# A graph attention kernel: the softmax bookkeeping of the first layer's chunk loop, turned by VectorE and run in one piece

**Trace summary.** The page is one execution under the profiler, slowest core; times in us unless marked ns, Lnnn a source line. Parts: engine busy times, 40 slices in busy tenths (PEclk is TensorE's granted clock), DMA queues, the critical chain, the costliest instruction groups (busy, mean ns, idle before and its releaser), DMA issues.

```text
span 2817.1 us, 30545 instructions
## 1 busy us (share of the span) xinstructions
PE 1715.6 (61%) x7573; PEld 1225.4 (43%) x7574; DVE 1537.2 (55%) x2384; ACT 406.0 (14%) x809; POOL 1656.5 (59%) x1791
## 2 busy tenths in 40 slices
PE   3834655554686437655655967777775556556555
PEld 1433434443455436444443445455553444444433
DVE  3245766766745776333334646676767533333368
ACT  0100000000021000000001444444442100000012
POOL 0072777777303806777772067777777777777710
PEclk8855777777797558686776987778887786777855
DMA  0363333333213633333332344445453333333311
GB/s 24 103 149 92 95 105 105 105 106 106 54 58 110 172 85 94 105 104 104 104 104 63 107 126 130 131 130 131 130 131 110 106 104 105 104 105 104 106 51 58
DMA packets 166453, 290.03 MB, mean 103 GB/s; under 512 B 37842, under 2 KB 113035, under 8 KB 166411
## 3 DMA queue, kind: packets, MB, share of 16 engines
q0 software_dynamic: 79872, 219.91, 27.6%
q1 hardware_dynamic: 86539, 69.66, 9.6%
HBM read 272.74 MB, written 16.68 MB: 103 GB/s over the span
## 4 chain that ended last, share of the span: by engine, by line
POOL 46%; issue 22%; PE 11%; DVE 10%; DMA 9%; SPq 1%; POOLq 1%; DVEq 0%; ACT 0%; ACTq 0%
POOL row_space L734 45%; DMA arena<-rows_block_dst 6%; PE ps L1023 2%; DVE arena L1948 2%; PE ps L809 2%; PE ps L1074 2%; DMA row_space<-tab_feat,index_slot 1%; DVE arena L1518 1%; PE ps L1118 1%; DVE arena L1941 1%; PE ps L1076 1%; DMA row_space<-tab_k,index_slot 1%; DVE arena L1748 1%; POOL index_slot L709 1%; PE ps L952 1%
## 5 line engine op out<-in xcount | busy, mean ns | idle before, releaser
L734 POOL DMA_INDIRECT row_space<-tab_feat,index_slot x832 | 834.2, 1003 | 374.5 <-issue 236.2
L928 PE MATMUL ps<-row_space,arena 128*128 128x257 f32 (+1 forms) x1664 | 574.9, 522 | 386.8 <-DVE row_space L1709 386.8
L928 PEld LDWEIGHTS ps<-row_space,arena 128*128 128x128 f32 x1664 | 440.8, 271 | 520.8 <-issue 422.7
L1708 DVE TENSOR_TENSOR row_space<-row_space,ps 128x2048 f32<-128x2048 f32 x104 | 237.8, 2287 | 577.3 <-DMA row_space<-tab_v,index_slot 301.1
L734 POOL DMA_INDIRECT row_space<-tab_v,index_slot x416 | 401.0, 964 | 123.8 <-issue 118.8
L734 POOL DMA_INDIRECT row_space<-tab_k,index_slot x416 | 394.0, 947 | 123.8 <-issue 116.7
L1023 PE MATMUL ps<-arena 128*128 128x265 f32 x832 | 253.2, 469 | 100.8 <-DVE arena L1952 53.0
L882 PE MATMUL ps<-row_space,arena 128*128 x832 | 277.9, 492 | 0.0
L709 POOL COPY index_slot<-src_i 128x16 int32 (+1 forms) x104 | 23.1, 222 | 405.0 <-SPq L425 404.7
L1023 PEld LDWEIGHTS ps<-arena 128*128 128x128 f32 x832 | 190.7, 235 | 152.6 <-issue 110.6
L1215 ACT COPY acc<-ps 128x265 f32<-128x265 f32 (+2 forms) x75 | 28.2, 376 | 1417.1 <-PE ps L928 916.3
(11 more groups left out here) (315 smaller groups left out, 2118.6 us busy)
## 6 DMA issues: line engine op xcount, KB each, us to landing
arena<-rows_block_dst SPq DMA_DIRECT2D x156, 128.0 KB
row_space<-tab_feat,index_slot POOLq DMA_INDIRECT x832
arena<-rows_src_low SPq DMA_DIRECT2D x52, 128.0 KB
arena<-rows_type SPq DMA_DIRECT2D x52, 128.0 KB
row_space<-tab_k,index_slot POOLq DMA_INDIRECT x416
row_space<-tab_v,index_slot POOLq DMA_INDIRECT x416
arena<-in_x_t SPq DMA_DIRECT2D x50, 128.0 KB, 2.2
tab_feat<-arena SPq DMA_DIRECT2D x25, 132.0 KB, 1.8
```

The lines of the kernel that those rows point to most:

```text
L734: nc.gpsimd.indirect_dma_start(wide_rows[:, s, g, 0:(D if n else WIDE)], None, table, bass.IndirectOffsetOnAxis(ap=index_slot[:, s, g:g + ...
L928: last = nc.tensor.matmul(ps[:, SUM_BANKS:2 * SUM_BANKS][:, bank, 0:width].rearrange("p a d -> p (a d)"), onehots_of[:, s, g, :], wide_row ...
L1708: vec.tensor_tensor(row, row, share.unsqueeze(3).broadcast_to([P, GROUP, heads, D // heads]), ALU.mult)
```

**Timings so far.**

| What | Before |
|---|---|
| median of three runs | 2816.07 us |
| the profiled execution's own time, and its span | 2818.92 us, 2817.1 us |
| first layer's sums: first VectorE instruction to last row of sums copied | about 267 to 787.7 us |
| one period (one chunk) of that loop, by the same gather in two periods | 41.02 us |
| one gather to the next on GpSimd, most of the time | 1.25 us (0.95 and 0.30 between) |
| VectorE, from the final scans to the end of the numerators (470.73 to 478.53) | 7.80 us |
| VectorE, the stitch (465.14 to 467.07) | 1.93 us |
| start: logits done, to first scan; scans done, to stitch; last short scan, to final scans | 0.85, 1.10, 1.29 us |
| end: last gather landed, to the last product of the stage | 740.8 to 787.3 us |

**Computes.**

```python
feat = (h @ fc_w.T).reshape(n, heads, out_feats)
el = jnp.sum(feat * attn_l, axis=-1)
er = jnp.sum(feat * attn_r, axis=-1)
e = jax.nn.leaky_relu(el[src] + er[dst], 0.2)
m = jax.ops.segment_max(e, dst, num_segments=n)
ex = jnp.exp(e - m[dst])
ssum = jax.ops.segment_sum(ex, dst, num_segments=n)
a = ex / ssum[dst]
rst = jax.ops.segment_sum(feat[src] * a[..., None], dst, num_segments=n)
```

**Modification.** VectorE turns the logits: two transposes in blocks of 32 x 32 and 16 copies of 32 x 64 elements that put the blocks in place in PSUM. It turns the lane ends with 8 transposes of one 32 x 32 block each and the carries with 8 more. TensorE keeps the turn back of the numerators and the factor product, and both move ahead of its fourth group. On VectorE the whole softmax of the next chunk, with the factor terms, runs in one piece between build 2 and build 3. The PSUM bank of the shares alternates between two, and TensorE's loop is unrolled by two.

```diff
@@ -245,8 +245,11 @@
         logits, tops, exp_in, exp_k, exp_out = v[2], v[3], v[4][:, 0:SPAN + 1], v[5][:, 0:SPAN + 1], v[6][:, 0:SPAN + 1]
         heads_top = logits
         gate0, gate1, from_left, from_right, before_row, after_row = (v[7][0:1, k * P:(k + 1) * P] for k in range(6))
+        turned = exp_in[:, 0:SPAN]
+        row_block, end_rows, carry_blocks = v[7][0:32], exp_k[0:32, 0:2 * P], exp_out[:, 0:64]
         tail_row = v[7][0:1, 6 * P:6 * P + H1 * (LANES + 1)].rearrange("p (h j) -> p h j", h=H1)
-        crossing, factor_rhs, factor, carry_cols = v[8], v[9], v[10], v[11]
+        crossing, factor_rhs, factor = v[8], v[9], v[10]
+        carry_cols = carry_blocks[:, 0:64:32]
         gaps = v[12].bitcast(BF16)[:, 0:CHUNKS * SPAN + 1]
         gate0_tab, gate1_tab, joint_tab, whole_tab = (
             v[13][0:1, k * CHUNKS * LANES:(k + 1) * CHUNKS * LANES] for k in range(4))
...
...
@@ -983,34 +986,16 @@
 
                 begin(pe, name, ["dve", "act"])
 
-                def transposed(c):
-                    pe.wait_ge(logits_made, c + 1)
-                    for x in range(2):
-                        last = nc.tensor.transpose(ps[:, TR_BANK, x * P:(x + 1) * P], logits[:, x:SPAN:2], ident[:])
-                    last.then_inc(logits_t, 1)
-
-                def lane_ends(c):
-                    pe.wait_ge(ends_made, c + 1)
-                    nc.tensor.matmul(ps[0:1, ROW_BANK, 0:P], heads_top[:, 0:1], ident[:], start=True, stop=True)
-                    nc.tensor.matmul(ps[0:1, ROW_BANK, P:2 * P], tops[:, SPAN - 1:SPAN], ident[:], start=True,
-                                     stop=True).then_inc(ends_t, 1)
-
-                def carries(c):
-                    pe.wait_ge(stitched, c + 1)
-                    nc.tensor.matmul(ps[:, ROW_BANK, 2 * P:2 * P + 1], before_row, ones[0:1, 0:1], start=True, stop=True)
-                    nc.tensor.matmul(ps[:, ROW_BANK, 2 * P + 1:2 * P + 2], after_row, ones[0:1, 0:1], start=True,
-                                     stop=True).then_inc(carried, 1)
-
-                def shares(c):
+                def shares(c, half):
                     pe.wait_ge(numer_made, c + 1)
-                    by_lane = ps[:, W_BANK, 0:SPAN].rearrange("p (j x h) -> p x h j", x=2, h=H1)
+                    by_lane = ps[:, W_BANKS[half], 0:SPAN].rearrange("p (j x h) -> p x h j", x=2, h=H1)
                     for x in range(2):
                         last = nc.tensor.transpose(by_lane[:, x], exp_out[:, x * P:(x + 1) * P], ident[:])
                     last.then_inc(shares_in, 1)
 
                 def factors(c):
                     pe.wait_ge(factor_in, c)
-                    nc.tensor.matmul(ps[:, ROW_BANK, 2 * P + 8:2 * P + 8 + H1], crossing, factor_rhs, start=True,
+                    nc.tensor.matmul(ps[:, TR_BANK, FACTOR_AT:FACTOR_AT + H1], crossing, factor_rhs, start=True,
                                      stop=True).then_inc(factor_made, 1)
 
                 def group_sums(c, s, banks, cleared):
@@ -1027,34 +1012,27 @@
                         if g % QUAD == QUAD - 1:
                             last.then_inc(sum_mm, 1)
 
-                def period(c, first, last):
+                def period(c, half, first, last):
                     banks, cleared = sum_banks(c, 0)
                     if not first:
 
                         pe.wait_ge(sum_mm, c * CHUNK_COUNT + CREDIT)
                     group_sums(c, 0, banks, cleared)
-                    if not last:
-                        transposed(c + 1)
                     group_sums(c, 1, banks, cleared)
-                    if not last:
-                        lane_ends(c + 1)
                     banks, cleared = sum_banks(c, 2)
                     group_sums(c, 2, banks, cleared)
                     if not last:
-                        carries(c + 1)
+                        shares(c + 1, 1 - half)
+                        factors(c + 1)
                     group_sums(c, 3, banks, cleared)
-                    if not last:
-                        shares(c + 1)
-                        factors(c + 1)
-
-                transposed(0)
-                lane_ends(0)
-                carries(0)
-                shares(0)
-                period(0, True, False)
-                with nc.tensor.Fori(0, CHUNKS - 2) as u:
-                    period(u + 1, False, False)
-                period(CHUNKS - 1, False, True)
+
+                shares(0, 0)
+                period(0, 0, True, False)
+                with nc.tensor.Fori(0, (CHUNKS - 3) // 2) as u:
+                    period(u * 2 + 1, 1, False, False)
+                    period(u * 2 + 2, 0, False, False)
+                period(CHUNKS - 2, 1, False, False)
+                period(CHUNKS - 1, 0, False, True)
                 pe.wait_ge(sum_mm, QUADS + TICKS + CREDIT)
                 end()
 
@@ -1824,7 +1802,7 @@
 
                 begin(dve, name, ["pe", "act"])
                 did(vec.memset(weighted[:, :, :, DEG:AW], 1.0))
-                did(vec.memset(tail_row, 0.0))
+                did(vec.memset(row_block, 0.0))
                 did(vec.memset(from_right, -BIG))
                 dve.wait_ge(bank_free, 1)
 
@@ -1846,20 +1824,39 @@
                     then(vec.tensor_tensor(logits.rearrange("p (h i) -> p i h", h=H1), own,
                                            by_item(H1)[:, bass.ds(c * CHUNK, CHUNK), :], ALU.add))
                     all_but(0)
-                    vec.scalar_tensor_tensor(logits, logits, 0.2, logits, ALU.mult, ALU.max).then_inc(logits_made, 1)
+                    then(vec.scalar_tensor_tensor(logits, logits, 0.2, logits, ALU.mult, ALU.max))
+
+                def turn_logits():
+
+                    all_but(0)
+                    for x in range(2):
+                        then(vec.transpose(turned[:, x * P:(x + 1) * P], logits[:, x:SPAN:2]))
+                    all_but(0)
+                    by_x = turned.rearrange("p (x e) -> p x e", x=2)
+                    for b in range(0, P, 32):
+                        for a in range(0, P, 32):
+                            last = vec.tensor_copy(
+                                ps[a:a + 32, TR_BANK, 0:SPAN].rearrange("p (x e) -> p x e", x=2)[:, :, b:b + 32],
+                                by_x[b:b + 32, :, a:a + 32])
+                    then(last)
 
                 def lane_tops(c):
 
-                    dve.wait_ge(logits_t, c + 1)
+                    all_but(0)
                     then(vec.tensor_tensor_scan(tops, gap_now[:, 0:SPAN], ps[:, TR_BANK, 0:SPAN], -BIG, ALU.add, ALU.max))
                     all_but(0)
-                    vec.tensor_tensor_scan(heads_top[:, ::-1], gap_now[:, 1:SPAN + 1][:, ::-1], tops[:, ::-1], -BIG,
-                                           ALU.add, ALU.max).then_inc(ends_made, 1)
+                    then(vec.tensor_tensor_scan(heads_top[:, ::-1], gap_now[:, 1:SPAN + 1][:, ::-1], tops[:, ::-1], -BIG,
+                                                ALU.add, ALU.max))
+                    all_but(0)
+                    for k, edge in enumerate((heads_top[:, 0:32], tops[:, SPAN - 32:SPAN][:, ::-1])):
+                        for q in range(0, P, 32):
+                            last = vec.transpose(end_rows[:, k * P + q:k * P + q + 32], edge[q:q + 32])
+                    then(last)
 
                 def stitch(c):
 
-                    head, tail = (by_head(ps[0:1, ROW_BANK, k * P:(k + 1) * P]) for k in range(2))
-                    dve.wait_ge(ends_t, c + 1)
+                    head, tail = (by_head(end_rows[0:1, k * P:(k + 1) * P]) for k in range(2))
+                    all_but(0)
                     then(vec.tensor_copy(tail_row[:, :, 1:LANES + 1], tail))
                     then(vec.tensor_tensor(by_head(from_right)[:, :, 0:LANES - 1], head[:, :, 1:LANES],
                                            in_chunk(joint_tab, c, 1, LANES), ALU.add))
@@ -1870,25 +1867,29 @@
                     then(vec.tensor_tensor_scan(after_row[:, ::-1], gate1[:, ::-1], from_right[:, ::-1], -BIG,
                                                 ALU.add, ALU.max))
                     all_but(1)
-                    vec.tensor_tensor_scan(before_row, gate0, from_left, -BIG, ALU.add, ALU.max).then_inc(stitched, 1)
-                    dve.wait_ge(stitched, c + 1)
+                    then(vec.tensor_tensor_scan(before_row, gate0, from_left, -BIG, ALU.add, ALU.max))
+                    all_but(0)
 
                     last = by_head(from_left)[:, :, 0:1]
                     then(vec.tensor_tensor(last, by_head(before_row)[:, :, LANES - 1:LANES],
                                            in_chunk(whole_tab, c, LANES - 1, LANES), ALU.add))
+                    for k in range(2):
+                        for q in range(0, P, 32):
+                            turned = vec.transpose(carry_blocks[q:q + 32, k * 32:(k + 1) * 32],
+                                                   row_block[:, (4 + k) * P + q:(4 + k) * P + q + 32])
```

(39 more changed lines are left out.)

**Forecast.** The prediction took GpSimd's gathers to bound the chunk loop, with the period unchanged at 41.0 us. It summed 2816 + 2 (start) + 2 (end) + 1 (stretched gathers) = 2821 us, between 2813 and 2836.

**After the run.** Run time went up by 1.3%.

The kernel after takes 2855.5 us (median of six runs, 2853.04 to 2856.31); the kernel before took 2817.69 us in the same series. The ratio is 1.0132, with a 95% interval of 1.0119 to 1.0145: the change costs about 38 us. The profiled spans are 2817.1 and 2853.5 us.

What follows compares the result with a forecast made beforehand.

Steps and rivals of the forecast that it cites:

- the fourth slot: In the chunk loop: its multiply, now behind the whole softmax, would let GpSimd start at 481.5; needed at 482.51, one microsecond left.
- GpSimd sets the period: In the chunk loop: 32 gathers of 1.25 us make 40 of the 41.02 us; VectorE is idle for 10.62 us.
- the turns taken from TensorE shorten nothing: In the chunk loop: removing TensorE's turns shortens nothing the period waits for; faster by over 0.2% got chance 0.08.
- turns 2 us dearer: In the loop: the slot would come 1 us late in each of 11 periods, and the time would be 2832 us.
- the price of the turns: On VectorE, at 0.13 us per instruction: logits' turn 2.8 us, lane ends 1.0, carries 0.9.
- the chain from the logits to the end of the fourth multiply: On VectorE in one period: builds, turn, scans, stitch, numerators and the rest take 27.4 us, from 453.30 to 480.7.
- the period stays at 41.0 us: In the chunk loop: with one microsecond left before GpSimd needs the slot, the period does not grow.
- Start: +2 us forecast: At the first chunk's softmax: three waits for TensorE (0.85, 1.10, 1.29 us) become about 5 us of VectorE work.
- End: +2 us forecast: At the last chunk: TensorE starts near 773 instead of 770.38, part regained through its shorter waits; 2 us more.
- Stretched gathers: +1 us forecast: On GpSimd: some gathers stretch under the new small VectorE instructions, which may add 1 us.

**Why the prediction was wrong.**

**The main cause.** The softmax, lengthened by the turns on VectorE, now stands ahead of the fourth group's multiply, whose end GpSimd waits for before it refills the fourth slot. That slot comes 2.64 us late in the period read; the period grows from 41.02 to 43.31 us, and the loop by 25.6 of the 37.0 us that the stage grows. With the fourth group's build moved ahead of the softmax again, and all turns left with VectorE, the period was 40.73 us; with the logits alone turned by TensorE again, and the softmax left where it is, it was 40.88 us. With eight of the sixteen copies left out it was 41.44 us. It takes the place and the length together. The other 11.4 us are the start and the end of the stage, 5.7 each, where the longer softmax counts once. The kernel with the build moved ahead paid there too, 5.7 us at the start and 8.9 at the end: it had no late slot and was still 14.7 us slower than the kernel before. With the logits turned by TensorE again it was 3.5 us slower.

**What the prediction had right.** It said that GpSimd sets the period, and that the turns taken from TensorE shorten nothing. That is so: VectorE waited for 10.62 us in the period before. It named the fourth slot as the place where the change can hurt, with 1.0 us to spare, and said that turns 2 us dearer would make it 1 us late in each of 11 periods. That mechanism is what happened, with a larger miss: 2.64 us late.

**The step that failed** is the price of the turns. A copy in the trace of before was followed after 0.13 us, and the prediction said: "at that pace I estimate the logits' turn at 2.8 us, the lane ends at 1.0 and the carries at 0.9". With these terms the chain from the logits to the end of the fourth multiply was put at 27.4 us; it is 30.75 (466.56 to 497.31). The turn took 4.35 us (+1.55); the lane ends 1.73 (+0.73); the stitch and the carries 3.57 together, where 2.8 was counted (+0.77). That is 3.05 of the 3.35 us; scans and numerators have nearly all the rest. The pace of 0.13 us was taken from a copy on 128 partitions followed by an instruction on the same partitions. It doesn't hold for a series that goes to another 32 partitions each time: there the copies stand 0.24 and the small transposes 0.21 us apart. Written to the partitions that they read from, which change only every fourth time, 16 copies of the same size took 2.46 us in place of 3.78. With a semaphore increment on each they took 4.04. Written into SBUF they took 3.18 at the stage's start and 3.59 in a period. So for the copies the change of partitions is the main part of the price; the small transposes were not tried on one block.

**A margin smaller than its error.** The prediction had the slot ready 1 us before GpSimd needed it. But 32 of the instructions ahead of it were priced from one pair of neighbours, and the parts that they belong to came out 3.05 us longer. The forecast "the period stays at 41.0 us", and with it the range up to 2836 us, rested on that margin.

**Start: +2 us forecast, +5.7 measured.** The forecast was three waits for TensorE, 3.24 us in all, becoming "about 5 us" of VectorE work; its own terms make 4.7, so 1.5 more, and it rounded up. Measured, the turn is 3.5 us (4.35 in place of a wait of 0.85), the lane ends 0.6 (1.72 for 1.10), the carries 0.8 (2.05 for 1.29), and the memset of 32 rows in place of one row, which was left out of the sum, 0.6 (0.81 for 0.17).

**End: +2 us forecast, +5.7 measured.** The order of events was right: the fourth group's sums start late, the rescale waits for them (2.26 us), and TensorE gets some of it back (1.8 us): its first 32 products of the last chunk took 7.43 us at a granted clock of 1.00 and not 9.26 at 0.80, after 0.92 us of idle time and not 3.93. But the longer softmax lies on this path too: TensorE starts the last chunk 37.0 us after its logits, where 32 had been forecast and 29.45 was measured before. 7.5 us later and 1.8 back make the 5.7.

**Stretched gathers: +1 us forecast, none measured.** The prediction allowed 1 us for gathers made longer by the new small instructions. GpSimd's busy time in the loop is 344.0 us, and it was 346.9 before.

The Trainium skill says ("VectorE: DVE Perf Modes", section "The three transpose paths") that VectorE transposes only within blocks of 32 x 32, where TensorE turns 128 x 128 at once. The trace agrees: VectorE's two transposes took 0.50 us and the 16 copies that put the blocks in place 3.78, against 0.70 us for TensorE's two.

**What to carry to other kernels.**

Where a ring of buffers couples two engines, the instruction that frees a slot has a deadline in each turn; before work is put ahead of it, work out both times on one axis, and don't count a margin that is smaller than the error of the added terms. An engine that is idle for 10 us of a period can still be late for one slot. Price short instructions by rows of the same kind and the same sequence of partitions: copies that go from one block of 32 partitions to another each time started here every 0.24 us, and those that stay every 0.125 us.

**What the runs showed of the hardware.**

A 32x64 copy on VectorE from SBUF into PSUM starts 0.12 to 0.13 us behind the one before it when both read and write the same 32 partitions, and 0.24 us behind when the block of partitions changes. Into SBUF, with the block changing, it is 0.20 us at the stage's start. An increment on each of the copies into PSUM costs 0.016 us more. More VectorE work did not make GpSimd's gathers slower: without a late slot the period was 40.73 us with 34.1 us of VectorE work in it, and 40.88 us with 29.85, both a little under the 41.02 of before with 26.8. Why it was less was not looked into.
